# A four-block transformer kernel: normalising queries and keys inside the projection stage

## The diff under test

`delta_norm` is gone and its work sits in `delta_project`. The squared lengths of images 0 to 3 get one square root and one reciprocal (after step 3 and in step 4), those of images 4 to 7 another after step 7. In steps 4 to 7 VectorE scales the queries and keys of the image four steps back and multiplies the keys with beta while they are still by tokens, TensorE turns all three (queries, keys, keys times beta) in three groups of four transposes, and ScalarE copies each group out; images 4 to 7 follow after the last step. Beta is now 12 more columns of the value projection, so `pB`, its 8 matmuls per image and its own sigmoid are gone. The tokens are no longer copied to `X` first; the sum is read from PSUM. The norm of the next image but one comes ahead of the next step. All loops of the stage are written out. Of the 96 transfers of values, 48 are issued in `delta_blocks` and 48 in `delta_solve`.

```diff
-VFIRST = 6
+VFIRST = 8
...
+    VB = C + NH
+    LAG = B // 2
...
-        wall = p.sb("wall", [HC, 2, 4 * C])
+        wall = p.sb("wall", [HC, 2, 3 * C + NH])
...
-        sv = p.sb("sv", [P, TPB, C])
+        sv = p.sb("sv", [P, NT, VB])
         sq = p.sb("sq", [P, TPB, 2 * C])
+        qk = p.sb("qk", [P, NT, 2 * C])
+        eps = p.sb("eps", [P, 1])
+        ssq = p.sb("ssq", [P, NT, 2 * NH])
+        rq = p.sb("rq", [P, NT, 2 * NH])
+        nq = [p.sb(f"nq{i}", [P, TPB, 3 * C]) for i in range(2)]
         pT = [p.ps(f"pT{i}", [P, 512]) for i in range(2)]
-        pC = [p.ps(f"pC{i}", [HC, 2, L]) for i in range(2)]
+        pC = p.ps("pC", [HC, 2, L])
         pQ = p.ps("pQ", [P, 2, 512])
         pV = p.ps("pV", [P, 512])
-        pB = p.ps("pB", [HC, 2, L])
-        v3 = pV[:, 0:TPB * C].rearrange("p (t c) -> p t c", t=TPB)
...
         @block.gpsimd
         def _(g):
+            g.memset(eps[:], 1e-6).then_inc(s_half, 1)
             nc.gpsimd.memset(k["mhalf"][:], -0.5).then_inc(s_half, 1)
-            g.wait_ge(s_half, 1)
-            with g.Fori(0, B) as b:
+            g.wait_ge(s_half, 2)
+            for b in range(B):
                 rstd(g, b, w, k["mhalf"], s_ve, s_rstd)
 
         @block.scalar
         def _(act):
             def channel_major(b, x):
                 act.wait_ge(s_tt, b + 1)
-                since(act, s_vp, 2 * (b - 1))
-                nc.scalar.copy(tC[x][:], pC[x][:]).then_inc(s_tc, 1)
+                since(act, s_vp, b - 1)
+                nc.scalar.copy(tC[x][:], pC[:]).then_inc(s_tc, 1)
+
+            def turned(b):
+                for j in range(3):
+                    act.wait_ge(s_nt, 3 * b + j + 1)
+                    dst = d["bK"][:, :, 2 * b:2 * b + 2, :] if j == 2 else d["KQ"][:, :, 2 * b:2 * b + 2, 1 - j, :]
+                    nc.scalar.copy(dst.rearrange("p n g i -> p g n i"),
+                                   pN[(3 * b + j) % 2][:].rearrange("p g (n i) -> p g n i", n=NCH)).then_inc(s_ev, 1)
+
+            def lengths(m):
+                part = slice(LAG * TPB * m, LAG * TPB * (m + 1))
+                act.wait_ge(s_ss, LAG * (m + 1))
+                nc.scalar.activation(rq[:, part, :], ssq[:, part, :], ACT.Sqrt, bias=eps[:]).then_inc(s_rt, 1)
 
             def step(b, x):
                 for t in range(TPB):
                     act.wait_ge(s_qp, 2 * b + t + 1)
                     since(act, s_qk, 2 * b)
                     nc.scalar.activation(sg[:, t, :], pQ[:, t, 0:2 * C], ACT.Sigmoid).then_inc(s_sig, 1)
-                since(act, s_v, b)
-                act.wait_ge(s_vp, 2 * b + 1)
-                nc.scalar.activation(sv[:], v3, ACT.Sigmoid).then_inc(s_sig, 1)
-                act.wait_ge(s_vp, 2 * b + 2)
-                nc.scalar.activation(d["beta"][:, :, ds(2 * b, 2), :].rearrange("p n g i -> p g n i"),
-                                     pB[:].rearrange("p g (n i) -> p g n i", n=NCH), ACT.Sigmoid).then_inc(s_vb, 1)
-                if exists(b + 1, B):
+                act.wait_ge(s_vp, b + 1)
+                nc.scalar.activation(sv[:, 2 * b:2 * b + 2, :], v3, ACT.Sigmoid).then_inc(s_sb, 1)
+                if b + 1 < B:
                     channel_major(b + 1, 1 - x)
                 act.wait_ge(s_qk, 2 * b + 2)
                 since(act, s_ss, b)
-                nc.scalar.activation(sq[:], d["qk"][:, ds(2 * b, 2), :], ACT.Square).then_inc(s_sq, 1)
-
+                nc.scalar.activation(sq[:], qk[:, 2 * b:2 * b + 2, :], ACT.Square).then_inc(s_sq, 1)
+                if b >= LAG:
+                    turned(b - LAG)
+                if b % LAG == LAG - 1:
+                    lengths(b // LAG)
+
+            act.wait_ge(s_half, 2)
             channel_major(0, 0)
-            steps(act, B, step)
+            for b in range(B):
+                step(b, b % 2)
+            for b in range(B - LAG, B):
+                turned(b)
 
         @block.tensor
         def _(pe):
             def token_major(b, x):
-                since(pe, s_tn, 2 * (b - 1))
+                since(pe, s_x, b - 1)
                 pe.wait_ge(s_load[x], 8 * (b - x) + 16)
                 for t in range(TPB):
                     for h in range(2):
                 last.then_inc(s_xt, 1)
 
             def channel_major(b, x):
-                since(pe, s_tc, b - 1)
+                since(pe, s_tc, b)
                 pe.wait_ge(s_tn, 2 * b + 2)
                 for t in range(TPB):
                     for h in range(2):
-                        last = pe.transpose(pC[x][:, h, t * P:(t + 1) * P], tn[x][:, t, h * HC:(h + 1) * HC], k["ident"][:])
+                        last = pe.transpose(pC[:, h, t * P:(t + 1) * P], tn[x][:, t, h * HC:(h + 1) * HC], k["ident"][:])
                 last.then_inc(s_tt, 1)
+
+            def turned(b):
+                for j in range(3):
+                    if j == 0:
+                        pe.wait_ge(s_nq, 2 * b + 2)
+                    if j == 2:
+                        pe.wait_ge(s_kb, b + 1)
+                    since(pe, s_ev, 3 * b + j - 1)
+                    for h in range(2):
+                        for t in range(TPB):
+                            at = j * C + h * HC
+                            last = pe.transpose(pN[(3 * b + j) % 2][:, h, t * P:(t + 1) * P], nq[b % 2][:, t, at:at + HC], k["ident"][:])
+                    last.then_inc(s_nt, 1)
 
             def step(b, x):
                 pe.wait_ge(s_tc, b + 1)
                 if exists(b + 2, B):
                     token_major(b + 2, x)
                 since(pe, s_v, b)
+                since(pe, s_sb, b)
                 for t in range(TPB):
                     for h in range(2):
-                        last = pe.matmul(v3[:, t, :], tC[x][:, h, t * P:(t + 1) * P], wall[:, h, 2 * C:3 * C], start=h == 0, stop=h == 1)
-                last.then_inc(s_vp, 1)
-                since(pe, s_vb, b)
-                for o in range(2):
-                    for h in range(2):
-                        col = 3 * C + o * HC
-                        last = pe.matmul(pB[:, o, :], wall[:, h, col:col + HC], tC[x][:, h, :], start=h == 0, stop=h == 1)
+                        last = pe.matmul(v3[:, t, :], tC[x][:, h, t * P:(t + 1) * P], wall[:, h, 2 * C:3 * C + NH], start=h == 0, stop=h == 1)
                 last.then_inc(s_vp, 1)
                 if exists(b + 1, B):
                     channel_major(b + 1, 1 - x)
+                if b >= LAG:
+                    turned(b - LAG)
 
             pe.wait_ge(s_ident, 16)
             token_major(0, 0)
             pe.wait_ge(s_wall, 16)
             channel_major(0, 0)
 
-            step(0, 0)
-            with pe.Fori(0, B // 2 - 2) as c:
-                step(2 * c + 1, 1)
-                step(2 * c + 2, 0)
-            for b in range(B - 3, B):
+            for b in range(B):
                 step(b, b % 2)
+            for b in range(B - LAG, B):
+                turned(b)
 
         @block.vector
         def _(v):
                 v.wait_ge(s_xt, b + 1)
                 for t in range(TPB):
                     v.bn_stats(w["st"][:, t, :], pT3[x][:, t, :]).then_inc(s_stat, 1)
+                since(v, s_tn, 2 * b)
                 v.wait_ge(s_stat, 2 * b + 2)
-                v.tensor_copy(k["X"][:, ds(2 * b, 2), :], pT3[x]).then_inc(s_xr, 1)
+                v.memset(w["carry"][:], 0.0)
                 for t in range(TPB):
                     v.bn_aggr(w["mv"][:, t, :], w["st"][:, t, :]).then_inc(s_mv, 1)
                 v.wait_ge(s_mv, 2 * b + 2)
                 for t in range(TPB):
                     v.tensor_scalar(tn[x][:, t, :], pT3[x][:, t, :], w["mv"][:, t, 0:1], w["rs"][:, t:t + 1], ALU.subtract,
                                     ALU.mult).then_inc(s_tn, 1)
-                v.wait_ge(s_xr, b + 1)
                 v.wait_ge(s_tn, 2 * b + 2)
-                v.tensor_tensor(k["X"][:, ds(2 * b, 2), :], k["X"][:, ds(2 * b, 2), :], tn[x][:], ALU.add).then_inc(s_x, 1)
+                v.tensor_tensor(k["X"][:, ds(2 * b, 2), :], pT3[x], tn[x][:], ALU.add).then_inc(s_x, 1)
+
+            def inverse(m):
+                part = slice(LAG * TPB * m, LAG * TPB * (m + 1))
+                v.wait_ge(s_rt, m + 1)
+                v.reciprocal(rq[:, part, :], rq[:, part, :]).then_inc(s_rq, 1)
+
+            def unit(b):
+                out = nq[b % 2]
+                v.wait_ge(s_rq, b // LAG + 1)
+                since(v, s_nt, 3 * (b - 1))
+                for t in range(TPB):
+                    v.tensor_tensor(out[:, t, 0:2 * C].rearrange("p (h e) -> p h e", e=HD),
+                                    qk[:, 2 * b + t, :].rearrange("p (h e) -> p h e", e=HD),
+                                    bcast(rq[:, 2 * b + t, :], 2, HD), ALU.mult).then_inc(s_nq, 1)
+                v.wait_ge(s_nq, 2 * b + 2)
+                n4 = out[:].rearrange("p t (h e) -> p t h e", e=HD)
+                v.tensor_tensor(n4[:, :, 2 * NH:3 * NH, :], n4[:, :, NH:2 * NH, :], bcast(sv[:, 2 * b:2 * b + 2, C:VB], 3, HD),
```

(70 more changed lines are left out.)

## The program it belongs to

```python
def l2norm(x, eps=1e-06):
    return x * jax.lax.rsqrt(jnp.sum(x * x, axis=-1, keepdims=True) + eps)
...
t = x.reshape(B, C, L).transpose(0, 2, 1)          # x is the channel norm of the input
...
q = l2norm(heads(jax.nn.silu(t @ Wq)))
k = l2norm(heads(jax.nn.silu(t @ Wk)))
v = heads(jax.nn.silu(t @ Wv))
beta = jax.nn.sigmoid(t @ Wb).transpose(0, 2, 1)
o = delta_rule_chunked(q, k, v, beta)              # per chunk: kk = k k^T, solve (I + beta kk) U = beta (v - k S), ...
out = t + o.transpose(0, 2, 1, 3).reshape(B, L, C) @ Wo
```

## Baseline

| What | Value |
|---|---|
| Time, median of 3 runs | 1236.63 us (1234.65 to 1239.89) |
| Profiled execution | 1236.92 us, its span 1235.3 us |
| TensorE busy over the span | 981.4 us (79%) |
| VectorE, ScalarE busy over the span | 602.0 us (49%), 407.0 us (33%) |
| Last VectorE instruction of `delta_project` | starts at 72.22 us |
| `delta_norm`: Sqrt on ScalarE, after a table load of 1.28 us | starts at 75.32 us, 0.61 us |
| `delta_norm`: reciprocal on VectorE, 128x384 | starts at 75.97 us, 2.55 us |
| `delta_norm`: copies out of PSUM on ScalarE, 16 of 96x512 | 583 ns each |
| `delta_norm`: transposes on TensorE, 16 for two images | 2.96 us at 93.22 us, 3.65 us at 99.23 us |
| Granted TensorE clock, 20 to 67 us | 1.00 |
| Granted TensorE clock, 73 to 80, 87 to 100, 100 to 107 us | 0.54, 0.64, 0.50 |
| Granted TensorE clock in `delta_blocks`, 108 to 120, 120 to 128, 128 to 136 us | 0.50, 0.71, 1.00 |
| `delta_blocks`: starts of three successive copies to `delta_LT` | 112.49, 115.41, 118.06 us; later 136.67, 138.65, 140.42 us |
| `delta_solve`: first and last work of the stage | 149.06 us, 189.74 us + 7.06 us |

### Profiler output for the unedited kernel

The page is one execution under the profiler, slowest core; times in us unless marked ns, Lnnn a source line. Parts: engine busy times, 40 slices in busy tenths (PEclk is TensorE's granted clock), DMA queues, the critical chain, the costliest instruction groups (busy, mean ns, idle before and its releaser), DMA issues. The chain is left out here.

```text
span 1235.3 us, 31752 instructions
## 1 busy us (share of the span) xinstructions
PE 981.4 (79%) x12696; PEld 767.2 (62%) x12697; DVE 602.0 (49%) x1275; ACT 407.0 (33%) x742; POOL 149.8 (12%) x145
## 2 busy tenths in 40 slices
PE   7847605778638999999579999999651699999997
PEld 4637605667635777777437777777651567777775
DVE  4654495997562222232254444433385344444443
ACT  3433405876101111111032222222240355545552
POOL 0100001443302111111231111000030000000000
PEclk9975856999658999999889999999955799999999
DMA  2111100000681111111110000000020000000000
GB/s 60 39 15 18 21 0 2 0 0 1 197 239 29 35 32 36 34 32 37 33 33 13 14 13 13 0 0 1 7 69 33 4 1 7 8 7 6 7 8 13
DMA packets 46373, 34.51 MB, mean 28 GB/s; under 512 B 30961, under 2 KB 41441, under 8 KB 45969
## 3 DMA queue, kind: packets, MB, share of 16 engines
q1 hardware_dynamic: 42402, 25.27, 7.6%
q0 software_dynamic: 3920, 8.56, 2.5%
HBM read 25.26 MB, written 6.98 MB: 26 GB/s over the span
## 5 line engine op out<-in xcount | busy, mean ns | idle before, releaser
L1000 PE MATMUL et_pH<-ffn_wf,et_xT 96*128 x312 | 113.3, 507 | 3.8 <-DVE et_xT L1040 0.6
L1772 PE MATMUL mx_pF<-mx_yC,all_w 97*128 97x256 f32 x384 | 97.8, 403 | 1.4 <-ACT mx_yC L1686 0.8
L1229 PE MATMUL dc_pY<-dc_yk,dc_sm 128*128 128x192 f32 x576 | 95.7, 327 | 0.5 <-DVE dc_sm L1295 0.5
L978 ACT ACTIVATE et_hid<-et_pH 128x768 f32<-128x768 f32 x39 | 31.6, 811 | 195.7 <-PE et_pH L1000 195.7
L1987 DVE TENSOR_REDUCE mx_nmz<-mx_pS 128x8 f32<-128x2048 f32 x24 | 55.0, 2293 | 83.5 <-PE mx_pS L1817 83.4
L1229 PEld LDWEIGHTS dc_pY<-dc_yk,dc_sm 128*128 128x128 f32 x576 | 93.4, 190 | 3.6 <-issue 2.9
L1048 DVE COPY et_ys<-et_pO 128x192 f32<-128x192 f32 x39 | 13.9, 357 | 153.1 <-PE et_pO L1017 153.1
L1772 PEld LDWEIGHTS mx_pF<-mx_yC,all_w 97*128 97x128 f32 x384 | 73.2, 198 | 23.8 <-issue 8.8
L1017 PEld LDWEIGHTS et_pO<-ffn_wp,et_hT 128*128 128x128 f32 x468 | 78.2, 190 | 11.4 <-issue 1.4
L1000 PEld LDWEIGHTS et_pH<-ffn_wf,et_xT 96*128 96x128 f32 x312 | 57.1, 193 | 45.1 <-issue 14.9
L1017 PE MATMUL et_pO<-ffn_wp,et_hT 128*128 x468 | 82.6, 326 | 1.1 <-DVE et_hT L1045 1.1
(11 more groups left out here) (298 smaller groups left out, 1862.8 us busy)
## 6 DMA issues: line engine op xcount, KB each, us to landing
ffn_wf<-in_wf SPq DMA_DIRECT2D x8, 576.0 KB, 17.0
ffn_wp<-in_wp SPq DMA_DIRECT2D x8, 576.0 KB, 19.1
outputs_by_expert<-et_ys SPq DMA_DIRECT2D x39, 96.0 KB, 1.6
conv_wd<-in_wd SPq DMA_DIRECT2D x1, 1728.0 KB
dp_xs<-in_x SPq DMA_DIRECT2D x8, 192.0 KB, 2.4
delta_V<-delta_Vt SPq DMA_DIRECT2D x96, 16.0 KB
tokens<-re_tn POOLq DMA_DIRECT2D x8, 192.0 KB, 7.7
out<-mx_yo SPq DMA_DIRECT2D x8, 192.0 KB, 2.1
```

Of the source, the lines that this page charges most:

```text
L1000: last = pe.matmul(pH[:, a, 0:HW], xT[x][:, h, :], f["wf"][:, h, ds(e, 1), a * HW:(a + 1) * HW].rearrange("p e c -> p (e c)"), start=h == ...
L1229: last = pe.matmul(y3[:, t, :], sm[:, q, t * P:(t + 1) * P], yk[:, q % 2, (q // 2) * C:(q // 2 + 1) * C], start=q == 0, stop=q == NK - 1)
L1772: last = pe.matmul(bank[:, a, :], w1[:, h, col + a * P:col + (a + 1) * P], yC[x][:, h, :], start=h == 0, stop=h == 1)
```

## On the chip

The edit saved 1.1% of the run time.

The kernel takes 1225.2 us (median of 4 runs, 1219.5 to 1228.6) against 1235.6 us before (4 runs, 1234.0 to 1239.9): 10.4 us less. The ratio is 0.989 with an interval of 0.986 to 0.992; here and in the table of the experiments it is an estimate over the runs and not the quotient of the two medians, from which it differs by up to 0.003. The prediction was 1219.5 us with a range of 1208 to 1230 us.

The account below looks back on a forecast made before the run. Up to 150 us the kernel was taken as short stages, each bound by a chain through three engines. Gains of 10 + 4.7 + 2 were summed to 17 us, giving 1219.5 us, with a range of 1208 to 1230 us.

Parts of the forecast that it names:

- three gains: Up to the solve: the stage ending earlier 10 us, fewer transfers in the blocks 4.7, higher TensorE clock there 2.
- the folded stage: Norm work moved into the projection: the stage ends near 95 us, some 10 us before the old pair of stages.
- the transfers: Blocks stage: with 48 transfers issued there it ends with its own work, 4.7 us earlier; the rest hide under the solve.
- the clock in the blocks: First five chunks of blocks at 2.0 us instead of 2.8 through a higher TensorE clock; up to 4 us, counted as 2.
- one late step: Projection from step 4 on: a serial chain of projection, sigmoids, norm, values, scaling, beta, transposes and issue, about 10.3 us.
- The early steps: Projection, steps 1 to 3: 6.6 us each without pB instead of 7.6, putting image 4's projection near 39 us.
- The second square root: After step 7: the last square root and reciprocal, forecast together with turning four images, from about 83 to 95 us.
- The late steps: Projection, steps 4 to 7: four serial steps of about 10.3 us, plus 2.7 for table reload and first reciprocal, reaching 83 us.
- worst case: Written-out steps cost 12.5 us each, half clock through the turning; stage ends near 111 us, time 1239 us; chance of slower 0.03.
- The turning of the last four images: End of the folded stage: 12 groups of transposes at about 0.85 us each, ending near 95 us.
- The late step of the sum: Whole kernel: what is won in the first 200 us arrives at the end, 17 us in the sum.

## Afterwards

### Why the prediction was right, and which step missed

The direction, the range and the list of three gains were right; the sum said 17 us and the kernel gave 10.4. In the profiles, up to the first matmul of the scan, the folded stage gave 4.1 us where 10 were forecast, the transfers 4.6 where 4.7 were, and the clock in the blocks 4.2 where 2 were. So two errors of opposite sign partly cancelled, and that the sum came as close as it did is in part luck. (The forecast's terms for one late step add up to 10.2 and not 10.3 us, and its three gains to 16.7 and not 17; neither changes the account.)

**The measured cause.** Up to the first matmul of the scan the change wins 12.5 us in the profiles. Of these, 4.0 come from the folded norm stage (blocks start at 102.9 instead of 106.9 us), and 8.8 from the blocks stage (33.4 us to the start of solve instead of 42.2), less 0.4 us in the solve. The 8.8 are two things. Between the blocks' last work and the solve, which waited for transfers still being issued, 1.2 us pass instead of 5.8; and the blocks' own work takes 32.2 us instead of 36.4, because TensorE spends 3.4 us of it at half clock instead of 17.8. With the transfers spread over three stages in the kernel before and nothing else changed, the time fell by 4.4 us. With 60 transfers put back into the blocks of the changed kernel, TensorE idled 9.9 us at the end of that stage, and the time was 1232.0 us, 6.3 below the kernel before. So in the changed kernel's profile the largest part of the gain lies in a stage whose computing the change did not touch. The medians do not fix that split: 4.4 us for the transfers alone and 6.3 for the fold with the 60 transfers left in the blocks already make 10.7, each of the two is uncertain by 3 us or more, and the folded stage by itself brought the blocks forward by 4.0 us in one profile and by 6.1 in another.

**The transfers: right.** Predicted 4.7 us, measured 4.4 with that part alone (the interval of its ratio, 0.994 to 0.999, is roughly 1.5 to 7.5 us), and 5.0 us less waiting at the start of the solve in its profile.

**The clock in the blocks: right in kind, too small.** Predicted 2 us, measured 4.2. The clock was at 1.00 when the blocks began and fell to half for only 3.4 us, and the first chunks came about 1.9 us apart instead of 2.7. With useless transposes added to the old norm stage the time from the blocks' start to the solve fell from 36.1 to 33.7 us, as the time at half clock fell from 13.2 to 6.6 us. This shows that it is the clock and not how the keys were laid down.

**The early steps: image 4 right, partly by luck.** Without the separate product for beta 6.6 us a step were forecast and 6.17 measured, and image 4 was projected from 39.2 us, as forecast (39). But from image 1's start of 20.20 us in the profile of before, three steps of 6.6 give 40.0; the forecast was a microsecond short of its own terms, image 1 in fact came at 20.7, and the shorter steps made up for it.

**The folded stage: this step failed.** It was said to end 10 us before the old pair of stages, at 95 us, and it ended at 100.8, 4.1 us before it; in the second profile of the same stage (the changed kernel with 60 transfers in the blocks) it ended at 98.7, 6.2 us before. Three terms belong to it.
- The second square root. This is the part that was too small in both profiles. "The last square root, reciprocal and the turning of four images" was given 12 us, of which the turning (12 groups at about 0.85) was 10.2. That left 1.8 us for what precedes it, and TensorE waited 4.9 in both: a last copy of 0.58, a table load of 1.28, a square root of 0.45, a reciprocal of 1.35 and a scaling of 1.03 us, one after the other. That is 3.1 us.
- The late steps. Steps 4 to 7 were given 43.9 us, priced at full clock, and took 46.4 in the changed kernel's profile, 2.5 us more, and 43.5 in the second, 0.4 us less. The order of events was right: TensorE turns an old image ahead of the next projection and waits for VectorE to scale it, 3.8, 2.4, 1.3 and 2.1 us. Left out was that the clock falls to half behind those waits, so that image 7's projection took 5.33 us instead of 2.85. In an execution in which useless transposes filled these waits and the clock stayed at 1.00, the same steps took 38.9 us: by that execution the chain had been priced 5 us too long, and the clock cost about 7.5 us in one profile and 4.5 in the other. The mean of 11.6 us a step lies between the 11.0 of the forecast and the 12.5 of its worst case.
- The turning of the last four images. It took 10.3 us, as forecast, but 5.8 us of that time ran at half clock; where the clock stayed at 1.00 it took 8.6 us. The agreement is luck.

The first two make 5.6 of the 5.8 us between 95 and 100.8. The Trainium skill, page "ScalarE: Activation LUTs", section "What ACT_TABLE_LOAD costs", puts a switch of tables at about 1283 ns for the load and about 2.66 us with a drain. The trace agrees with the first and not with the second: the load from 39.92 us is followed by the square root at 41.22, the next load starts at 41.69 and its sigmoid at 42.98, 1.3 us per switch.

**What was there to be had.** The fold could have given far more. With TensorE and ScalarE turning each image one step later, so that no projection queues behind the wait for VectorE, the stage ended at 86.6 us instead of 100.8 and the kernel took 1210.7 us, 14.5 less than the changed one. VectorE's order was the same in both. So of the 32 us of the removed stage, 4 were gained in the changed kernel and some 14 more went into waits of TensorE's own queue and the half clock behind them. How these 14 divide between wait and clock is not settled: with the waits filled by useless transposes the stage ended at 90.6 us in one execution, but the median of four runs was 1222.5 us, only 2.7 below the changed kernel.

**After the scan.** Of the 12.5 us, 12.0 were left at the first expert matmul and 9.2 at batch norm in the profiled execution. Between those two it took 502.1 us; in the profiles of the kernel before and of the five variants it took 499.2 to 499.9, with the same instructions. So these 2.8 us belong to that execution and not to the change, and the changed kernel's four runs spread over 9 us. The late step of the sum, that what is won in the first 200 us arrives at the end, holds within that spread.

### What to carry to other kernels

When a stage is folded into another, place each engine's share of the old item behind the work of the next item, not ahead of it: an in-order queue passes a wait on to everything behind it. Before counting a faster stage as a gain, look at what else ends in it: here the 4 us from the clock could be had only after the transfers had been moved out. And look at the stage after the one that was changed: an idle stretch of TensorE can be paid once in the wait and again in the clock of what follows. In the seven profiles the blocks ran from 3.4 to 17.8 us at half clock, and their own work took from 32.2 to 36.4 us, longer with more time at half clock.

### What the runs showed of the hardware

- Work without use made the kernel faster. In the kernel with the values in three parts, 88 transposes of the identity whose result nobody reads took 7.4 us off (1233.9 to 1226.5 us): 4.0 in the stage that held them and 2.4 up to the end of the next. The Trainium skill, page "TensorE: Matmul & The Clock Gate", section "Part 1: The HAM clock gate (the "warmup" mystery)", says that the throttled state is the default and that activity releases the clock, between 1.2 and 2.4 GHz; the trace agrees, with a granted clock of 0.50 or 1.00 in every stretch in which it does not change, and its mean at 0.97 in place of 0.74 from 87 to 100 us once the waits were filled.
- The clock fell behind short waits. Image 7's projection in the changed kernel ran at 0.50, though the longest wait of TensorE in the 9 us before it was 1.28 us.
- The same folded stage met the clock differently in two executions: image 7's projection took 5.33 us in one and 3.51 in the other, and its steps 4 to 7 took 46.4 and 43.5 us. This does not explain every spread: the four runs of the changed kernel with filled waits lay between 1212.9 and 1230.4 us, and the slowest had a mean clock of 0.900, above the 0.893 of the run that took 1221.8 us.
